# Attention batches finished on chip, a new octet order, and expert preparation placed inside attention

### What does this kernel compute?

```python
# attention: 16 heads of 8; target = layernorm(x), source = ctx
q, k, v = Wq @ target + bq, Wk @ source + bk, Wv @ source + bv
dot = einsum('bhdt,bhds->bhts', q, k) / sqrt(8)
dot = mask * dot - (1 - mask) * 1e6
amap = softmax(dot, axis=-1) * mask
x = x + tanh(g_xattn[1]) * einsum('bhts,bhds->bhdt', amap, v)   # as (128, 256) per batch
# experts: 8 routed (176 wide, top 2) and one shared (704 wide)
h = layernorm(x)
probs = softmax(h @ gate_w.T); combine = top-2 of probs, renormalised
moe = sum_e combine[e] * (silu(h @ w_gate[e]) * (h @ w_up[e])) @ w_down[e]
shared = (silu(h @ sw_gate) * (h @ sw_up)) @ sw_down * sigmoid(h @ shared_gate_w)
x = x + tanh(g_ffn[1]) * (moe + shared)
```

### Which lines change?

- `weigh` is cut into halves of four heads, without the matmuls by zeros, and the octet order changes: the first half of an octet is weighed at its end, the second in the next octet; `add_max` stands ahead of `score(o, 5)`.
- The value tile's columns are laid out so that a head's sums lie 16 partitions from its values, at alternating sides. ScalarE copies the left half of the PSUM bank twice, each scaled by a 0/1 column (`side`); VectorE adds the masked right half, giving one tile of values and one of sums; takes the reciprocal of the 128x256 sums; and shuffles it by 16 partitions. `regroup`, `give_back` and their DRAM transfers are gone.
- `add_attention(b)` follows within the octet; batch statistics are taken one by one inside the octet loop, the layernorm of the expert stage moves from VectorE to GpSimd, and so do the weight roundings that VectorE and ScalarE did for the first chunks.
- The second group of tokens is turned in two parts (batches 4 to 6, then 7) instead of one, and its router comes before unit 3's gates.

```diff
+        SWAP = [16 + c for c in range(16)] + list(range(16))
+        def head_columns(r, first, step):
+            t = flat((CT, OT)[r][:, :, :, :])
+            return bass.AP(t.tensor, t.offset + first, [list(t.ap[0]), [128, 2 * 4], [step, 2], [40, 2], [1, HD1]])
...
-            def regroup(b):
...
-            def give_back(b):
...
+            def take_parts(b):
+                act.wait_ge(S["pv_done"], 4 * b + 4)
...
+                for e in range(2):
+                    act.activation(OV[b % 2][:, e * L:(e + 1) * L], PS[:, 6, 0:L], ACT.Copy, scale=side[:, e:e + 1]).then_inc(S["parts_done"], 1)
...
+                for i in range(3):
                     exp_head(o, i)
+                if o % 2 == 0 and o > 0:
+                    take_parts(o // 2 - 1)
+                exp_head(o, 3)
                 exp_head(o, 4)
-                exp_head(o, 5)
                 if o + 1 < NO:
                     take_q2(o + 1)
+                exp_head(o, 5)
...
             def add_attention(b):
                 r = b % 2
-                pool.wait_ge(vn_in[r], 16 * (b // 2) + 16)
-                pool.wait_ge(rd_in[r], 16 * (b // 2) + 16)
+                pool.wait_ge(S["rc_done"], b + 1)
...
+            def split_ahead(c):
+                pool.wait_ge(S["e_ps"], 32 * (c + 1))
+                pool.wait_ge(w_in[c % 2], 16 * (c // 2) + 16)
+                pool.tensor_copy(WHI[c], WST[c % 2]).then_inc(S["whi_done"], 1)
+                split_low(c, c)
+            def normalise(k, bs):
+                pool.wait_ge(S["rstd_done"], k)
+                for b in bs:
+                    pool.tensor_scalar(XN[:, b, :], X[:, b, :], mv[:, b, 0:1], rstd[:, b:b + 1], ALU.subtract, ALU.mult).then_inc(S["xn_done"], 1)
+            for o in range(NO - 2):
+                negate_max(o + 2)
+                if o % 2 == 0 and o > 0:
+                    spread_v(o // 2 + 1)
+                    add_attention(o // 2 - 1)
+                if o == 5:
+                    split_ahead(0)
+                    clear(CBT[0], ZR)
+                if o == 9:
+                    split_ahead(1)
+                    clear(CBT[1])
+                if o == 11:
+                    power(7, slice(0, 4))
+                    normalise(7, range(4))
+                if o == 13:
+                    split_ahead(2)
...
-            def take_ov(b):
...
-            def reciprocal_of(b):
...
+            def finish(b):
+                sums, inv = VD[b % 2][:, 0:L], OV[b % 2][:, L:2 * L]
+                dve.wait_ge(S["parts_done"], 2 * b + 2)
+                need(dve, "x3_done", 3 * (b - 1) + 1 if b > 1 else 0)
+                for e, part in ((1, sums), (0, inv)):
+                    ins = dve.scalar_tensor_tensor(out=part, in0=PS[:, 6, L:2 * L], scalar=side[:, e:e + 1],
+                                                   in1=OV[b % 2][:, (1 - e) * L:(2 - e) * L], op0=ALU.mult, op1=ALU.add)
+                    ins.then_inc(S["sums_done" if e else "ov_done"], 1)
+                dve.wait_ge(S["ov_done"], b + 1)
+                after(dve, dve.reciprocal(inv, inv), "inv_done", b + 1)
+                dve.stream_shuffle(VD[b % 2][:, L:2 * L], inv, SWAP).then_inc(S["rc_done"], 1)
...
+            for o in range(NO - 2):
                 for p in range(4):
+                    maximum(o + 2, p)
+                    if o % 2 == 0 and o > 0 and p == 0:
+                        finish(o // 2 - 1)
+                if o % 2 == 1 and o > 4:
+                    sums_of((o - 5) // 2)
+                if o == 11:
+                    variance(range(4))
...
+            finish(B - 2)
+            sums_of(5)
...
+            take_x(1, slice(0, 4), banks(2, 2))
...
+            sums_of(6)
+            variance(range(4, 7))
...
             route(0)
             expert_weights(0)
+            finish(B - 1)
...
             split_weights(0)
+            sums_of(7)
+            variance(range(7, 8))
             gate_hidden(0, 0)
+            take_x(2, slice(4, 7), banks(2, 2)[:, 0:768])
             gate_hidden(0, 1)
+            take_x(3, slice(7, 8), PS[:, 3, 256:512])
             gate_hidden(0, 2)
...
             route(1)
+            gate_hidden(0, 3)
             expert_weights(1)
             split_weights(1)
...
+            def weigh(o, a):
...
+                pe.wait_ge(S["p_done"], 8 * o + 4 * a + 4)
...
                 for k in range(2):
                     for g in range(4):
-                        last = mm(PS[32 * g:32 * g + 32, 6, c], nought[:, :], PR[o % 2][4 + g][:, k * L:(k + 1) * L],
-                                  start=False, stop=(not first and k == 1), skip_group_check=True)
+                        last = mm(PS[32 * g:32 * g + 32, 6, c], VZ[b % 2][:, k, g, 2 * (o % 2) + a, :], PR[o % 2][4 * a + g][:, k * L:(k + 1) * L],
+                                  start=(first and a == 0 and k == 0), stop=(not first and a == 1 and k == 1), skip_group_check=True)
...
                 score(o, 2)
                 if o > 0:
-                    weigh(o - 1)
+                    weigh(o - 1, 1)
                 score(o, 3)
                 ahead(1)
                 score(o, 4)
-                score(o, 5)
-                if between:
-                    between()
                 if o + 1 < NO:
                     add_max(o + 1)
+                score(o, 5)
                 ahead(2)
                 score(o, 6)
+                ahead(3)
                 score(o, 7)
-                ahead(3)
+                weigh(o, 0)
...
+            octet(NO - 2, (lambda: None, lambda: turn_early(0), lambda: turn_early(1)))
             pe.wait_ge(S["router_in"], 32)
-            octet(NO - 1, lambda: logits(0))
-            weigh(NO - 1)
+            octet(NO - 1, (lambda: None, lambda: logits(0)))
+            weigh(NO - 1, 1)
...
             gate_up(0, 1, 0)
+            turn_x([(k, b, place(3 * k + b - 4)) for k in range(2) for b in range(4, 7)])
             down(0, 0, 0)
             gate_up(0, 2, 0)
+            turn_x([(k, 7, place(6 + k)) for k in range(2)])
             down(0, 1, 0)
+            logits(1)
             gate_up(0, 3, 0)
-            turn_x(1)
             down(0, 2, 0)
-            logits(1)
             down(0, 3, 0)
```

More of the change, by code:

```diff
@@ L82, in flamingo_program @@
         W3P = sb("W3P", [128, 2, 128])
-        nought = sb("nought", [128, 32])
-        dc = sb("dc", [128, 2, 32])
-        rc = sb("rc", [128, 2, 32])
+        side = sb("side", [128, 2])
         osb = sb("osb", [128, 2, 4, L])
@@ L150, in flamingo_program @@
         ak_dram = scratch("ak_dram", [8, B, L])
-        od_dram = scratch("od_dram", [B, 4, 2, 2, 16, L])
-        rd_dram = scratch("rd_dram", [B, NH1, L])
         names = """ctx_in cr_in ct_in consts_in kern_in attn_in msk_in mask_in router_in
@@ L159, in flamingo_program @@
             xs_done xr_done xq_t xq_done qT_ps qT_done f_ps ys_done yr_done x2_done q_ps q_done q_hi q_lo
-            s_ps s_used nm_done aux_ps q2_done e_ps p_done pv_done ov_done od_out rc_done rd_out
+            s_ps s_used nm_done aux_ps q2_done e_ps p_done pv_done parts_done sums_done ov_done inv_done rc_done side_done
             x3_done xt_ps xt_done xth_done xtl_done l_ps l_done l_exp cb_done
@@ L168, in flamingo_program @@
         w_in = [sem(f"w_in{j}") for j in range(2)]
-        vn_in = [sem(f"vn_in{j}") for j in range(2)]
-        dc_in = [sem(f"dc_in{j}") for j in range(2)]
-        rd_in = [sem(f"rd_in{j}") for j in range(2)]
         block = stack.enter_context(nc.Block())
@@ L189, in use_of_max @@
         def use_of_max(o):
-            return 9 * o - 2 if o else 0
+            return 9 * o - 3 if o else 0
         def use_of_score(o, i):
-            return 9 * o + 1 + i + i // 6
+            return 9 * o + 1 + i + i // 5
         def turn_bank(use):
@@ L312, in _ @@
             load_w(1, 1, True)
[L313 to L316, removed]
             for c in range(2, 4):
                 load_w(c, c % 2)
-            give_back(B - 2)
-            regroup(B - 1)
-            give_back(B - 1)
             with sp.Fori(1, NCH // 4) as i:
@@ L430, in exp_head @@
                 act.wait_ge(S["e_ps"], 8 * o + i + 1)
-                if i == 0:
-                    need(act, "pv_done", o - 1)
+                if i % 4 == 0:
+                    need(act, "pv_done", 2 * o - 3 + i // 4 if o > 1 else 0)
                 act.activation(PR[o % 2][i], PS[:, turn_bank(use_of_score(o, i)), :], ACT.Exp).then_inc(S["p_done"], 1)
@@ L439, in take_q2 @@
                 act.activation(Q2[:, o % 2, :, :].rearrange("p a l -> p (a l)"), PS[:, turn_bank(use_of_max(o)), :], ACT.Copy).then_inc(S["q2_done"], 1)
+            def take_parts(b):
+                act.wait_ge(S["pv_done"], 4 * b + 4)
+                need(act, "inv_done", b - 1)
+                need(act, "rc_done", b - 1)
+                for e in range(2):
```

(182 more changed lines are left out.)

### Where does the old version spend its time?

One profiled execution on the slowest core, in us unless ns is written; L12 is line 12 of the kernel. 1 busy time (PEld: TensorE's weight loads), 2 busy tenths in 40 slices (PEclk: granted clock), 3 DMA queues, 4 the chain that ended last, 5 costly groups with the idle time before them and its releaser, 6 DMA issues.

```text
span 437.2 us, 7124 instructions
## 1 busy us (share of the span) xinstructions
PE 387.6 (89%) x2677; PEld 267.9 (61%) x2682; DVE 284.0 (65%) x437; ACT 170.8 (39%) x307; POOL 132.1 (30%) x153
## 2 busy tenths in 40 slices
PE   6999999686769989898988897598999999999995
PEld 4634446242245656555654456476888888888884
DVE  5999998987695768684866544357545454545455
ACT  4400016543224757565755142133532442342321
POOL 2775977504300110212245411240330330140100
PEclk9899999799965999999999689889999999999999
DMA  8644222702250011111111300210220130030002
GB/s 278 215 73 140 53 100 98 289 0 85 105 185 1 9 31 40 39 46 34 40 38 52 111 1 21 62 67 0 79 92 1 42 105 21 16 110 0 0 1 96
DMA packets 22459, 30.39 MB, mean 70 GB/s; under 512 B 5016, under 2 KB 15520, under 8 KB 22304
## 3 DMA queue, kind: packets, MB, share of 16 engines
q1 hardware_dynamic: 21424, 29.48, 20.9%
q10 hardware_dynamic: 1008, 0.54, 0.4%
HBM read 20.31 MB, written 3.41 MB: 54 GB/s over the span
## 4 chain that ended last, share of the span: by engine, by line
PE 61%; DVE 21%; DMA 6%; issue 4%; POOL 2%; ACT 2%; SPq 1%; DVEq 0%; POOLq 0%
PE PS L1212 7%; PE PS L1302 6%; PE PS L1303 6%; PE PS L1304 6%; DVE negm L875 4%; PE PS L1159 3%; PE PS L1320 3%; PE PS L1319 3%; PE PS L1318 3%; PE PS L1216 3%; PE PS L1109 3%; PE PS L1196 2%; PE PS L1058 2%; PE PS L1059 2%; PE PS L1062 2%
## 5 line engine op out<-in xcount | busy, mean ns | idle before, releaser
L875 DVE TENSOR_REDUCE negm<-PS 128x4 f32<-128x1024 f32 x64 | 75.2, 1214 | 34.7 <-PE PS L1159 34.6
L633 POOL TENSOR_TENSOR KS<-C,QS 128x768 fp32r<-128x768 f32 x17 | 31.3, 1846 | 114.8 <-ACT QS L470 114.8
L483 ACT ACTIVATE QS<-osb 128x512 fp32r<-128x512 f32 x34 | 21.5, 632 | 90.8 <-DVE osb L968 90.8
L1302 PE MATMUL PS<-HI,QS 128*128 128x512 f32 x136 | 54.0, 397 | 0.0
L1303 PE MATMUL PS<-LO,QS 128*128 128x512 f32 x136 | 53.8, 395 | 0.0
L1304 PE MATMUL PS<-HI,KS 128*128 128x512 f32 x136 | 53.4, 393 | 0.0
L965 DVE TENSOR_TENSOR KVP<-KVP,PS 128x512 f32<-128x512 f32 x34 | 23.3, 685 | 45.5 <-PE PS L1304 45.4
L433 ACT ACTIVATE KVP<-PS 128x512 f32<-128x512 f32 x64 | 34.3, 606 | 34.5 <-PE PS L1196 34.4
L1196 PE MATMUL PS<-Q,KS 32*128 32x256 f32 x256 | 42.9, 346 | 0.3
L1318 PE MATMUL PS<-QS 128*128 128x256 f32 x136 | 39.2, 288 | 3.1 <-DVE KS L975 3.1
L1319 PE MATMUL PS<-KS,QS 128*128 128x256 f32 x136 | 39.0, 287 | 0.0
(11 more groups left out here) (200 smaller groups left out, 737.2 us busy)
## 6 DMA issues: line engine op xcount, KB each, us to landing
C<-wpack_in SPq DMA_DIRECT2D x17, 448.0 KB, 3.2
KS<-KVP SPq DMA_DIRECT2D x12, 256.0 KB, 2.7
T<-kpad_in SPq DMA_DIRECT2D x16, 128.0 KB, 3.0
QS<-HI SPq DMA_DIRECT2D x8, 256.0 KB, 2.6
od_dram<-T SPq DMA_DIRECT2D x16, 128.0 KB
X<-x_in SPq DMA_DIRECT2D x2, 512.0 KB, 5.2
VA<-ctxT_in SPq DMA_DIRECT2D x1, 1024.0 KB, 8.5
C<-ctx_in SPq DMA_DIRECT2D x1, 1024.0 KB, 6.1
```

The costliest lines, as they stand in the source:

```text
L875: dve.tensor_reduce(negm[:, o % 2, p // 2, g:g + 2, :], banks(g, 2).rearrange("p (g h s) -> p g h s", g=2, h=2), AX.X, ALU.max, negate=Tru ...
L1302: mm(o, WHI[r][:, c], xh[:, k, :, :], start=(k == 0), stop=False)
```

### What were the times without the change?

| | before |
|---|---|
| median of 3 runs, us | 439.72 (439.17 to 440.3) |
| profiled execution, us | 439.26 (span 437.2) |
| TensorE busy | 387.6 us, 89% |
| VectorE busy | 284.0 us, 65% |
| ScalarE busy | 170.8 us, 39% |
| GpSimd busy | 132.1 us, 30% |
| VectorE maxima (L875), 64 of them | 75.2 us, 1214 ns each |
| stretch 140 to 160 us (attention): TensorE, VectorE, ScalarE busy | 17.96, 13.70, 13.71 us of 20 |
| stretch 260 to 280 us (first experts): the same | 13.82, 7.10, 2.72 us of 20 |
| stretch 360 to 437 us (later experts): the same | 71.92, 36.89, 24.16 us of 77 |

### Did it help?

New time over old: 1.0155, so slower.

The changed kernel takes 447.63 us (444.0 to 449.33, 4 runs) against 439.75 us: a ratio of 1.0155, interval 1.010 to 1.021. It is slower by 1.6%; 411 us was forecast. The profiled execution took 449.33 us, its span is 446.6 us, and the mean granted clock of TensorE over the span is 0.847 (before: 0.945).

A forecast was written before the change was run, and what follows sets the result against it. The prediction took VectorE to become attention's limit, with the larger gain in TensorE's waits behind steady attention. Its terms were 439.7 - 2 - 15 - 12, about 411 us, range 400 to 421.

The forecast's parts named there:

- 0.86 us of pure cost in each octet: In attention: removing the matmuls by zeros frees 0.86 us of TensorE per octet, about 12 us over fourteen, not all expected back.
- attention gains about 2 us: In steady attention: VectorE becomes the limit, nearly 14 us of its work per two octets against a 14.1 us period.
- The reciprocal of 256 elements: On VectorE, once per two octets: estimated at 1.7 to 2.2 us, from about 5.8 ns an element.
- VectorE's work for two octets: In attention: maxima plus about 3.9 us of sums, reciprocal, shuffle and moved statistics, nearly 14 us in all.
- its way to the slow side: Finishing sits badly between maxima, 16.5 us per octet pair, 14 us more; routing still holds experts; 440 us or more; slower: 0.03.
- 12.5 us of waiting and the zero matmuls of the last octets, 15 us: Last four octets of attention, 40.8 us against 28.3 at the steady period: the DRAM wait and zero matmuls go, saving 15 us.
- The head of the experts, 40.4 to 28 us: From the last weighing's end to the second group's first weight-broadcast matmul: 40.4 us falls to about 28, saving 12 us.
- the last term: The 12 us saving between the last weighing's end and the second group's first weight-broadcast matmul.

### Why was the prediction wrong?

**Main cause.** The kernel got slower because TensorE ran at 1.2 GHz through most of attention. It stayed there because the finishing of each batch, 3.1 us in one piece on VectorE, left TensorE idle, while the matmuls by zeros, with which the clock came back within 7 us of a wait, were gone. Of the 20.33 us that a batch took, 18.85 were TensorE's own work at half clock and only 1.48 the wait. Eight spare matmuls put into that wait, with all else as changed, took the time from 447.63 to 414.57 us and the clock from 160 to 240 us from 0.51 to 1.00. That is 33 us, more than the 8 us lost: with these eight in, the change is 25 us faster than before.

**The step that failed** is an unspoken one: all durations were taken at the full clock. The forecast treated the zero matmuls as 0.86 us of pure cost in each octet, and a wait of TensorE as the time it lasts. Both also act on the clock. So the term "attention gains about 2 us" became a loss of 24 us:

| us against before | forecast | the change | with the eight spare matmuls |
|---|---|---|---|
| up to the twelfth octet's weighing (ends at 219.56 us before) | -2 | +24.3 | -1.5 |
| from there to the end of the last weighing | -15 | -8.5 | -13.9 |
| from there to the second group's first weight-broadcast matmul | -12 | -6.4 | -8.1 |
| behind it (135 us) | 0 | 0 | 0 |

In the kernel before, taking the zeros out alone changed nothing (439.41 against 439.44 us), with the mean clock down from 0.945 to 0.90. In the changed kernel, putting them back alone gave 443.72 us: the clock still fell at the waits of 2.8 us, and rose again. The wait and the missing zeros work together, as the longest stretch at half clock in steady attention shows: some 7 us with zeros and the wait (the changed kernel with the zeros put back), 14 us without zeros and without the wait (the kernel before without its zeros), 24 us without zeros and with waits of 0.5 us (the finishing cut into three pieces), 88 us without zeros and with the whole wait (the change).

**Attention gains only about 2 us, VectorE being the limit.** With the wait filled by the spare matmuls the gain was 1.5 us, but not for the reason given; that the size fits is in part luck. The reciprocal of 256 elements was estimated well (1.7 to 2.2 us; it took 1.75). VectorE's work for two octets was put at nearly 14 us, though, and measured 12.7, so it was not the limit at 14.23 us a batch. Cut into three pieces behind different maxima, the same instructions ran at 12.65 us a batch where the clock was full, against 14.1 before, with VectorE busy 12.2 of them. What was not asked is how that work lies among the maxima. The forecast named a bad placing as its way to the slow side, with a pair of octets at 16.5 us from the waits alone; it was 20.33 us, because the clock was halved as well. Cut up, the kernel took 417.33 us, so the sum of VectorE's work was not what made it slow. With the finishing on an eighth of its columns, the rest left out, it took 416.36 us, hardly less than cut up.

**12.5 us of waiting and the zero matmuls of the last octets, 15 us.** With the wait filled 13.9 us came back here, and the last weighing ended at 246.45 us instead of 261.84: mechanism and size hold at the full clock.

**The head of the experts, 40.4 to 28 us.** It went to 34.0 us, and to 32.3 us with the wait filled: right in kind, 4 to 6 us too hopeful. Between the broadcast matmuls of the fourth and the fifth expert unit lie 12.3 us in the changed kernel, where later units follow every 4.4 us. The routing of the second group runs on VectorE there, among the gates, but its end was not what was waited for: it was done at 303.75 us, and TensorE took it up at 308.97, after other work. TensorE is busy 8.8 of the 12.3 us; it waits 2.0 us for a gate product of VectorE, and 1.5 us for the routing weights to be split into high and low halves once they are transposed.

With 8 us for the last term instead of 12, the terms give 439.7 - 2 - 15 - 8 = 415 us, and 414.57 was measured once the clock was kept. The sum nearly holds at the full clock; that clock was not checked.

On the clock, the Trainium skill ("TensorE: Matmul & The Clock Gate", section "HAM oscillation — how this bites in real kernels") describes a matmul kernel whose waits for transfers between bursts of matmuls bring the half rate, so that the next burst starts slow. The trace agrees for the wait on VectorE here: 1.00 before the wait of 2.8 us at 148 us, 0.50 from 151 us on.

What stays open: which property of TensorE's work lets the clock come back, and so why it stayed low for 88 us. Without zeros it also fell where there was no long wait: with waits of 0.7 us or less, one stretch of 20 us was at 0.53. Whether the spare matmuls help by filling the wait alone, or also by their form (bf16, 128x512), is not separated; cutting the finishing up, with no matmul added, shows that most of the time comes back without them. Keeping the zeros together with the cut-up finishing was not tried, nor was moving the reciprocal to another engine.

### What carries over to other kernels?

Work that looks useless, such as matmuls by zeros, may be holding TensorE's clock: before crediting its removal, read the granted clock of that stage and ask what TensorE will do instead. When work moves onto an engine that feeds TensorE, the longest piece between two of the results that TensorE waits for matters as much as the sum: cut the piece up (417.33 us here), or give TensorE something to do in the gap (414.57 us). And judge a change stage by stage at the granted clock, since a busy share near 93% was half speed here.

### What was not expected of the hardware?

- Half speed can last while TensorE is busy: in the changed kernel it was busy 18.52 of every 20 us and stayed at 0.50 from 151 to about 239 us, with one wait of 1.48 us per batch. With spare matmuls in that wait the clock was 1.00 from 160 to 240 us.
- A fall to half speed needs no long wait: with the finishing cut up, and no wait on a maximum above 0.5 us, the clock was 0.50 from about 210 to 234 us.
- VectorE's reciprocal grows with its elements per partition: 180 ns for 4, 343 for 32, 1753 for 256 and 3342 for 512 (f32, 128 partitions), about 6.2 ns an element from 32 on. The shuffle of 128x256 took 434 ns, a masked sum from PSUM 475 to 484 ns.
